# Gated cross-attention with a soft mixture-of-experts layer: scores in plain float32, head by head, one set of banks, at the end of each step

## The chip, the cores and the metric

One NeuronCore of one Trainium2 chip runs the whole program. The metric is the device time of one execution in microseconds (us), the median of three runs. Beside it stands one execution taken by the hardware profiler. Its span, from the first to the last instruction, is what the rows below are cut from.

## The reference

There are 8 batches of 256 tokens with 256 features, and for each batch a context of 120 rows with 128 features. The attention has 16 heads of 64 features. A mixture of 16 experts with 16 slots each follows. Cut to what matters:

```
x = x + tanh(g_xattn[0]) * xattn(layernorm(x), ctx, Wq, Wk, Wv, Wo, bo)
x = x + tanh(g_ffn[0])   * soft_moe(layernorm(x), gamma, beta, mu, scale, w1, b1, w2, b2)

# xattn
qh, kh, vh = heads(q @ Wq), heads(kv @ Wk), heads(kv @ Wv)      # 16 heads of 64
attn = softmax(einsum('bhnd,bhmd->bhnm', qh, kh) * 64 ** -0.5)  # 256 x 120 per head
out  = heads_joined(einsum('bhnm,bhmd->bhnd', attn, vh)) @ Wo + bo

# soft_moe
logits = einsum(unit(xn) * scale, unit(mu))                     # 256 tokens x 256 slots
dispatch, combine = softmax over tokens' experts, softmax over all slots
slot_in  = einsum(xn, dispatch);  h = gelu(slot_in @ w1 + b1);  slot_out = h @ w2 + b2
out = einsum(slot_out, combine)
```

## The kernel before

**Numbers.** TensorE has a fast mode for operands of type float32r that keeps only part of a float32. Most products here are made of three fast ones: each operand is written as a high part (`_h`, rounded by ScalarE's copy) and a low part (`_l`, the difference, made by VectorE's `split`), and `product` adds up high times high, high times low and low times high. Four kinds of matmul work on plain float32 instead: keys and values in `project` (lines 961 and 962), transposes, and the experts' two layers.

**Work.** Heads are handled in pairs, 8 pairs a batch, 64 in all. For a pair, TensorE projects queries, keys and values into one bank (`project`), ScalarE and VectorE split them (`proj_high`, `proj_low`), TensorE makes the scores (`score`), VectorE takes the maximum of each row (`maxima`), ScalarE makes the exponentials and their sums (`exps`), VectorE the reciprocals (`reciprocals`), GpSimd multiplies (`normalise`), TensorE transposes the probabilities (`transpose_prob`), ScalarE and VectorE split them (`probT_high`, `probT_low`), TensorE multiplies by the values (`attend`), and the result is split again (`attn_high`, `attn_low`). The two heads of a pair lie in partitions 0 to 63 and 64 to 127 of the queries. The keys are laid out with zeros between them (`k_h`, `k_l`: 128 rows by 240 columns), so that one matmul with 128 rows gives the scores of both heads for 128 tokens.

**Order.** Every engine runs its own written list, in order. The list is a loop over batches, and in it 8 steps, `p` = 0 to 7. A step does stages of different pairs, so that they overlap: on TensorE `project` for pair p+3, `score` for pair p+2, `transpose_prob` for pair p and `attend` for pair p-1. Between them stands work of the next batch (its normalisation, `norm1_stats`, `norm1`, `guess1`, and the transposes of x and context) and all of the previous batch's work after the attention: `output_projection` and `x1_stats` at p = 1, `x1_gamma`, `x1_hat` at p = 2, `square_sums`, `xn2T_high`, `xn2T_low`, `guess3`, `token_scale` at p = 3, `logits_scaled`, `disp_max` at p = 4, and so on. The helper `near(stage, b, p, lag, ...)` calls a stage for pair p + lag, of the neighbour batch where needed. `AHEAD` is 3 and `AHEAD_S` is 2. Semaphores count finished stages, and an engine waits on the counts it needs.

**Buffers.** The scores alternate between two banks, `scores_ps[p % 2]`, and `score` for pair g waits only for the exponentials of pair g-2. Probabilities, maxima and sums have two buffers each.

The orders that matter here are these, on VectorE and TensorE:

```
reciprocals(p+1); maxima(p+2); proj_low(p+3); probT_low(p); attn_low(p-1)     # VectorE, lines 838 to 868
project(p+3); score(p+2); transpose_prob(p); attend(p-1)                      # TensorE, lines 1081 to 1098
exps(p+1); proj_high(p+3); probT_high(p); attn_high(p-1)                      # ScalarE, lines 547 to 573
```

Of the kernel before, what the change touches and what calls it, by code (L numbers as in the profile page):

```python
# [34 lines left out]
def flamingo_layer(nc, x, ctx_kv, g_xattn, g_ffn, Wq, Wk, Wv, Wo, bo, ln_gamma, ln_beta, mu, scale,  # L35
# [21 lines left out]
    with ExitStack() as top:  # L57
# [9 lines left out]

        scores_ps = [bank(f"scores_ps{i}") for i in range(2)]
        proj_ps = [bank(f"proj_ps{i}") for i in range(2)]
# [7 lines left out]
        y_last_ps = proj_ps  # L77
        hid_ps = (scores_ps[0], scores_ps[1], probT_ps, attn_ps)
        so_ps = (proj_ps[0], proj_ps[1], scores_ps[0], scores_ps[1])
        back_ps = (probT_ps, attn_ps)  # L80
        mix_ps = scores_ps

# [52 lines left out]
        with ExitStack() as attention:  # L135
            wq_h = sb(attention, "wq_h", [P, DC, INNER], F32R)
            wq_l = sb(attention, "wq_l", [P, DC, INNER], F32R)
            wk = sb(attention, "wk", [P, INNER])
            wv = sb(attention, "wv", [P, INNER])
            ctx_in = sb(attention, "ctx_in", [M, KV])  # L140
            ctxT = sb(attention, "ctxT", [P, M])
            ctxT_next = sb(attention, "ctxT_next", [P, M])
            xn = sb(attention, "xn", [P, NT, D])
            xT_h = sb(attention, "xT_h", [P, DC, N], F32R)
            xT_l = sb(attention, "xT_l", [P, DC, N], F32R)
            q_h = sb(attention, "q_h", [P, QR, N], F32R)
            q_l = sb(attention, "q_l", [P, QR, N], F32R)

            k_h = sb(attention, "k_h", [P, QR, K2], F32R)
            k_l = sb(attention, "k_l", [P, QR, K2], F32R)  # L150

            v_h = sb(attention, "v_h", [M, VR, 2, P], F32R)
            v_l = sb(attention, "v_l", [M, VR, 2, P], F32R)
            prob = sb(attention, "prob", [P, 2, NT, 2, M])
# [127 lines left out]
        def _(pool):  # L282
# [19 lines left out]
            def normalise(b, p):  # L302
# [4 lines left out]
                pool.wait_ge(rec_ready, g + 1)  # L307
                pr = prob[:, r, :, :, :].rearrange("p t h m -> p (t h) m")
                nc.gpsimd.tensor_tensor(pr, pr, prob_rec[:, r, :].unsqueeze(2).broadcast_to([P, NT * 2, M]),  # L309
# [56 lines left out]
        def _(act):  # L366
# [32 lines left out]
            def proj_high(b, p):  # L399

                g, q, ps = 8 * b + p, p % QR, proj_ps[p % 2]
                act.wait_ge(proj_done, g + 1)
                wait(act, scores_done, g - QR + 1)
                wait(act, attn_done, g - VR + 1)
                copy(q_h[:, q, :], ps[:, 0:N], QK_SCALE)
                for h in range(2):
                    c = slice(h * HEAD, (h + 1) * HEAD)
                    copy(k_h[c, q, h * M:(h + 1) * M], ps[c, N:N + M])
                copy(v_cols(v_h, p), ps[0:M, N + M:N + M + P].rearrange("m (h d) -> m h d", h=2)).then_inc(projh_ready, 1)

            def exps(b, p):
# [4 lines left out]
                wait(act, rec_ready, g - 1)  # L416
                for t in range(NT):
                    for h in range(2):
                        j = 2 * t + h
                        last = nc.scalar.activation(prob[:, r, t, h, :], scores_ps[r][:, j * M:(j + 1) * M], ACT.Exp,  # L420
                                                    bias=neg_max[:, r, j:j + 1], accum_out=prob_sum[:, r, j:j + 1])
# [95 lines left out]
            nc.scalar.preload_act_table_set("natural_log_exp_and_others")  # L517
            act.wait_ge(zeros_ready, 4)
            proj_high(0, 0)
# [101 lines left out]
        def _(dve):  # L621
# [57 lines left out]
            def proj_low(b, p):  # L679
                g, q, ps = 8 * b + p, p % QR, proj_ps[p % 2]  # L680
                dve.wait_ge(projh_ready, g + 1)
                split(q_l[:, q, :], ps[:, 0:N], q_h[:, q, :], QK_SCALE)
                for h in range(2):
                    c = slice(h * HEAD, (h + 1) * HEAD)
                    m = slice(h * M, (h + 1) * M)
                    split(k_l[c, q, m], ps[c, N:N + M], k_h[c, q, m])
                split(v_cols(v_l, p), ps[0:M, N + M:N + M + P].rearrange("m (h d) -> m h d", h=2),
                      v_cols(v_h, p)).then_inc(projl_ready, 1)

            def maxima(b, p):  # L690
                g, r = 8 * b + p, p % 2
                dve.wait_ge(scores_done, g + 1)
                wait(dve, exp_done, g - 1)
                V.tensor_reduce(neg_max[:, r, :], scores_ps[r][:, 0:4 * M].rearrange("p (j m) -> p j m", m=M),  # L694
                                axis=AX.X, op=ALU.max, negate=True).then_inc(negmax_ready, 1)
# [104 lines left out]

            for t in (k_h, k_l):
                V.memset(t[:, :, :].rearrange("p r m -> p (r m)").bitcast(F32), 0.0).then_inc(zeros_ready, 1)
            norm1_stats(0, x0_loaded)
# [28 lines left out]
            def step_loop(b, first, last):  # L832
                for p in range(PAIRS):
# [10 lines left out]
                    if not first:  # L844
# [4 lines left out]
                        if p == 5:  # L849
                            disp_norm(b - 1)  # L850
                    near(maxima, b, p, AHEAD_S, first, last)
                    near(proj_low, b, p, AHEAD, first, last)
# [8 lines left out]
                    if not first:  # L861
# [4 lines left out]
                        if p == 4:  # L866
                            disp_max(b - 1)
                    near(attn_low, b, p, -1, first, last)
                    if not first:
                        if p == 5:  # L870
# [52 lines left out]
        def _(pe):  # L923
# [41 lines left out]
            def score(b, p):  # L965

                g, r, q = 8 * b + p, p % 2, p % QR
                pe.wait_ge(projl_ready, g + 1)
                wait(pe, exp_done, g - 1)
                for t in range(NT):  # L970
                    c = slice(t * P, (t + 1) * P)
                    last = product(scores_ps[r][:, t * K2:(t + 1) * K2],
                                   [(q_h[:, q, c], q_l[:, q, c], k_h[:, q, :], k_l[:, q, :])])
                last.then_inc(scores_done, 1)

            def transpose_prob(b, p):
# [3 lines left out]
                for h in range(2):  # L980
                    for t in range(NT):
                        o = h * N + t * P
                        last = nc.tensor.transpose(probT_ps[0:M, o:o + P], prob[:, r, t, h, :], ident[:, :])  # L983
                last.then_inc(probT_done, 1)
# [90 lines left out]
            def step_loop(b, first, last):  # L1075
                for p in range(PAIRS):
# [5 lines left out]
                    if not first and p == 1:  # L1082
                        output_projection(b - 1, 0, PAIRS // 2, not last)
                    near(score, b, p, AHEAD_S, first, last)
                    if not last and p == 0:
# [10 lines left out]
                    if not first and p == 1:  # L1096
                        output_projection(b - 1, PAIRS // 2, PAIRS)
                    near(attend, b, p, -1, first, last)
                    if not first and p == 4:
                        transpose_logits(b - 1)  # L1100
# [107 lines left out]
```

## Time and profile before

| | |
|---|---|
| device time, median of 3 runs | 390.43 us |
| the runs | 387.63 to 392.12 us |
| span of the profiled execution | 388.4 us |
| mean granted TensorE clock in it | 0.969 |
| busy: TensorE, VectorE, ScalarE, GpSimd | 333.2, 314.2, 288.9, 102.8 us |
| instructions | 8790 |

Busy time is the time in which at least one instruction of the engine is in flight. On TensorE, and to a lesser degree on the others, instructions overlap: the next one is issued before the last one has ended, so the distance of two starts says what an instruction costs its own engine, and its end says when another engine can go on. What lies outside the span (about 2 us between 388.4 and the median) is start and end of the execution. The attention of all batches takes the stretch from about 20 to 328 us, and the experts the rest.

### The profile page before, as it was taken

To read this page: it belongs to the slowest core of one execution; us is meant where nothing else is said; L and a number is where in the kernel's file an instruction comes from. 1 tells how busy PE (TensorE), PEld (TensorE's weight loads), DVE (VectorE), ACT (ScalarE), POOL (GpSimd) and SP (SyncE) were. 2 spreads that over 40 slices of the span, in tenths; PEclk is the share of its full clock that TensorE was granted. 3 is DMA by queue.
4 is the path that set the end of the run, shared out by engine and by line. 5 is a ranking of instruction groups with operands and counts; after the bars stand their busy time and mean duration, and the time that the engine had idled before them with its cause. 6 is when DMAs were issued, how large, how long until landed. Compare 5 with 4: busy or idle time off the path is not lost. (4 is left out here: it accounts for less than half of the span.)

```text
span 388.4 us, 8790 instructions
## 1 busy us (share of the span) xinstructions
PE 333.2 (86%) x2669; PEld 318.6 (82%) x2669; DVE 314.2 (81%) x906; ACT 288.9 (74%) x1159; POOL 102.8 (26%) x102
## 2 busy tenths in 40 slices
PE   1869889889988998899889988998899889359896
PEld 0769789789977997799779977997799779348796
DVE  5469798999899889988998899989996994740655
ACT  3779985999599959995999599959994894246121
POOL 7246252223122413241324132412231134100000
PEclk9989999999999999999999999999999899769989
DMA  7930000000000000000000000000000073000024
GB/s 234 294 100 3 2 7 2 1 3 9 1 3 0 8 0 0 0 6 0 0 0 6 0 0 0 0 0 0 0 0 3 0 161 58 3 1 0 2 81 137
DMA packets 10082, 10.90 MB, mean 28 GB/s; under 512 B 809, under 2 KB 9193, under 8 KB 10057
## 3 DMA queue, kind: packets, MB, share of 16 engines
q1 hardware_dynamic: 9578, 9.69, 8.9%
q0 software_dynamic: 208, 0.40, 0.6%
q10 hardware_dynamic: 272, 0.52, 0.4%
q8 instruction: 12, 0.20, 0.2%
q14 instruction: 12, 0.10, 0.1%
HBM read 8.51 MB, written 2.10 MB: 27 GB/s over the span
## 5 line engine op out<-in xcount | busy, mean ns | idle before, releaser
L309 POOL TENSOR_TENSOR prob<-prob,prob_rec 128x480 f32<-128x480 f32 x64 | 64.1, 1001 | 163.7 <-DVE prob_rec L711 163.7
L420 ACT ACTIVATE prob<-scores_ps,neg_max 128x120 f32<-128x120 f32 x256 | 89.0, 369 | 5.6 <-DVE neg_max L694 5.6
L420 ACT ACTIVATION_READ_ACCUMULATOR prob<-scores_ps,neg_max 128x1 f32 x256 | 55.2, 216 | 0.0
L930 PE MATMUL scores_ps<-k_h,q_h 128*128 128x240 f32 x128 | 40.3, 315 | 12.4 <-DVE v_l L627 10.3
L371 ACT ACTIVATE probT_h<-probT_ps 120x512 fp32r<-120x512 f32 x64 | 38.2, 597 | 10.6 <-PE probT_ps L983 10.5
L627 DVE TENSOR_TENSOR probT_l<-probT_ps,probT_h 120x512 fp32r<-120x512 f32 x64 | 43.6, 682 | 2.4 <-ACT probT_h L371 2.4
L930 PE MATMUL proj_ps<-xT_h,wq_h 128*128 128x256 f32 x128 | 39.3, 307 | 6.6 <-issue 3.5
L694 DVE TENSOR_REDUCE neg_max<-scores_ps 128x4 f32<-128x480 f32 x64 | 41.3, 646 | 4.0 <-PE scores_ps L930 3.6
L930 PE MATMUL attn_ps<-probT_h,v_h 120*128 120x256 f32 x128 | 41.0, 321 | 2.8 <-DVE attn_l L627 2.8
L371 ACT ACTIVATE attn_h<-attn_ps 128x256 fp32r<-128x256 f32 x64 | 24.6, 384 | 21.7 <-PE attn_ps L930 21.2
L983 PE MATMUL probT_ps<-ident,prob 128*120 128x128 f32 x256 | 39.5, 278 | 0.6 <-DVE probT_l L627 0.3
L930 PEld LDWEIGHTS scores_ps<-k_h,q_h 128*128 128x128 f32 x128 | 24.2, 189 | 15.3 <-DVE v_l L627 12.5
L930 PE MATMUL proj_ps<-xT_l,wq_h 128*128 128x256 f32 x128 | 36.5, 285 | 0.0
L930 PE MATMUL attn_ps<-probT_h,v_l 120*128 120x256 f32 x128 | 36.4, 284 | 0.0
L930 PE MATMUL attn_ps<-probT_l,v_h 120*128 120x256 f32 x128 | 36.4, 284 | 0.0
L930 PE MATMUL proj_ps<-xT_h,wq_l 128*128 128x256 f32 x128 | 36.3, 283 | 0.0
L627 DVE TENSOR_TENSOR k_l<-proj_ps,k_h 64x120 fp32r<-64x120 f32 x128 | 35.1, 274 | 0.8
L930 PE MATMUL scores_ps<-k_h,q_l 128*128 128x240 f32 x128 | 35.2, 275 | 0.0
L930 PE MATMUL scores_ps<-k_l,q_h 128*128 128x240 f32 x128 | 35.2, 275 | 0.0
L371 ACT ACTIVATE k_h<-proj_ps 64x120 fp32r<-64x120 f32 x128 | 34.2, 267 | 0.7
L628 DVE SCALAR_TENSOR_TENSOR q_l<-proj_ps,q_h 128x256 fp32r<-128x256 f32 x64 | 26.6, 416 | 9.6 <-ACT v_h L371 9.6
L930 PEld LDWEIGHTS proj_ps<-xT_h,wq_h 128*128 128x128 f32 x128 | 25.1, 196 | 8.8 <-issue 7.5
(179 smaller groups left out, 1103.6 us busy)
## 6 DMA issues: line engine op xcount, KB each, us to landing
out_dram<-out_t SPq DMA_DIRECT2D x8, 256.0 KB, 2.1
x_all<-in_x_dram SPq DMA_DIRECT2D x1, 1792.0 KB, 16.3
slot_in<-in_L_xattn_Wo_dram SPq DMA_DIRECT2D x1, 1024.0 KB, 18.5
w_t<-in_L_ffn_w_dram SPq DMA_DIRECT2D x1, 1024.0 KB
slot_in<-in_L_xattn_Wq_dram ACTq DMA_DIRECT2D x1, 512.0 KB, 4.7
wk<-in_L_xattn_Wk_dram SPq DMA_DIRECT2D x1, 512.0 KB, 5.8
wv<-in_L_xattn_Wv_dram SPq DMA_DIRECT2D x1, 512.0 KB, 7.4
slot_in<-in_L_xattn_Wq_dram SPq DMA_DIRECT2D x1, 512.0 KB, 11.3
```

The lines of the kernel that those rows point to most:

```text
L309: nc.gpsimd.tensor_tensor(pr, pr, prob_rec[:, r, :].unsqueeze(2).broadcast_to([P, NT * 2, M]), ALU.mult).then_inc(prob_ready, 1)
L371: return nc.scalar.activation(dst, src, ACT.Copy, scale=scale)
L420: last = nc.scalar.activation(prob[:, r, t, h, :], scores_ps[r][:, j * M:(j + 1) * M], ACT.Exp, bias=neg_max[:, r, j:j + 1], accum_out=pro ...
L627: return V.tensor_tensor(dst_l, src, dst_h.bitcast(F32), ALU.subtract)
L628: return V.scalar_tensor_tensor(dst_l, src, scale, dst_h.bitcast(F32), ALU.mult, ALU.subtract)
L694: V.tensor_reduce(neg_max[:, r, :], scores_ps[r][:, 0:4 * M].rearrange("p (j m) -> p j m", m=M), axis=AX.X, op=ALU.max, negate=True).then_ ...
L930: last = nc.tensor.matmul(o, lhs, rhs, start=start and i == 0, stop=stop and i == n - 1)
L983: last = nc.tensor.transpose(probT_ps[0:M, o:o + P], prob[:, r, t, h, :], ident[:, :])
```

## The change

The scores are no longer made of split operands. `proj_high` copies the queries and keys once each, as float32 (`q_t`, `k_t`), and `proj_low` splits only the values. `score` makes four matmuls, one for each head and each half of the tokens, with 64 rows and 120 columns. The heads go to two banks of one tensor, `scores_ps[:, 0]` and `scores_ps[:, 1]`, both used by every pair: `score` for pair g now waits for the exponentials of pair g-1. And in each step `score` moves behind `attend` on TensorE's list, and `maxima` behind `attn_low` on VectorE's. The probabilities are laid out by head and then by token half.

```diff
-        scores_ps = [bank(f"scores_ps{i}") for i in range(2)]
+        scores_ps = top.enter_context(nc.psum_tensor("scores_ps", [P, 2, 512], F32))
...
-            q_h = sb(attention, "q_h", [P, QR, N], F32R)
-            q_l = sb(attention, "q_l", [P, QR, N], F32R)
-
-            k_h = sb(attention, "k_h", [P, QR, K2], F32R)
-            k_l = sb(attention, "k_l", [P, QR, K2], F32R)
+            q_t = sb(attention, "q_t", [P, QR, N])
+            k_t = sb(attention, "k_t", [P, QR, M])
...
-                copy(q_h[:, q, :], ps[:, 0:N], QK_SCALE)
-                for h in range(2):
-                    c = slice(h * HEAD, (h + 1) * HEAD)
-                    copy(k_h[c, q, h * M:(h + 1) * M], ps[c, N:N + M])
+                copy(q_t[:, q, :], ps[:, 0:N], QK_SCALE)
+                copy(k_t[:, q, :], ps[:, N:N + M])
...
-                for t in range(NT):
-                    for h in range(2):
-                        j = 2 * t + h
-                        last = nc.scalar.activation(prob[:, r, t, h, :], scores_ps[r][:, j * M:(j + 1) * M], ACT.Exp,
+                for h in range(2):
+                    for t in range(NT):
+                        j = NT * h + t
+                        last = nc.scalar.activation(prob[:, r, h, t, :], scores_ps[:, h, t * M:(t + 1) * M], ACT.Exp,
...
-                split(q_l[:, q, :], ps[:, 0:N], q_h[:, q, :], QK_SCALE)
-                for h in range(2):
-                    c = slice(h * HEAD, (h + 1) * HEAD)
-                    m = slice(h * M, (h + 1) * M)
-                    split(k_l[c, q, m], ps[c, N:N + M], k_h[c, q, m])
...
-                V.tensor_reduce(neg_max[:, r, :], scores_ps[r][:, 0:4 * M].rearrange("p (j m) -> p j m", m=M),
+                V.tensor_reduce(neg_max[:, r, :], scores_ps[:, :, 0:K2].rearrange("p h (t m) -> p h t m", m=M),
...
-            for t in (k_h, k_l):
-                V.memset(t[:, :, :].rearrange("p r m -> p (r m)").bitcast(F32), 0.0).then_inc(zeros_ready, 1)
...
-                    near(maxima, b, p, AHEAD_S, first, last)
                     near(proj_low, b, p, AHEAD, first, last)
...
                     near(attn_low, b, p, -1, first, last)
+                    near(maxima, b, p, AHEAD_S, first, last)
...
-                pe.wait_ge(projl_ready, g + 1)
-                wait(pe, exp_done, g - 1)
-                for t in range(NT):
-                    c = slice(t * P, (t + 1) * P)
-                    last = product(scores_ps[r][:, t * K2:(t + 1) * K2],
-                                   [(q_h[:, q, c], q_l[:, q, c], k_h[:, q, :], k_l[:, q, :])])
+                g, q = 8 * b + p, p % QR
+                pe.wait_ge(projh_ready, g + 1)
+                wait(pe, exp_done, g)
+                for t in range(NT):
+                    for h in range(2):
+                        d = slice(h * HEAD, (h + 1) * HEAD)
+                        last = nc.tensor.matmul(scores_ps[:, h, t * M:(t + 1) * M], q_t[d, q, t * P:(t + 1) * P],
+                                                k_t[d, q, :], start=True, stop=True)
...
-                    near(score, b, p, AHEAD_S, first, last)
                     if not last and p == 0:
...
                     near(attend, b, p, -1, first, last)
+                    near(score, b, p, AHEAD_S, first, last)
```

How the rows stand on VectorE in step 2 of a batch that has both neighbours, before. `neg_max` is what `maxima` writes, `prob_rec` what `reciprocals` writes, and the two `xn` rows with `gamma` and `beta` are `x1_gamma` and `x1_hat`:

```order
L711 RECIPROCAL prob_rec<-prob_sum 128x4
L734 SCALAR_TENSOR_TENSOR xn<-x_all,mv,gamma 128x256 x2
L694 TENSOR_REDUCE neg_max<-scores_ps 128x4
L628 SCALAR_TENSOR_TENSOR q_l<-proj_ps,q_h 128x256
L627 TENSOR_TENSOR k_l<-proj_ps,k_h 64x120 x2
L627 TENSOR_TENSOR v_l<-proj_ps,v_h 120x2x64
L641 SCALAR_TENSOR_TENSOR nt<-nt 128x2
L642 TENSOR_TENSOR nt<-nt 128x2
L643 SCALAR_TENSOR_TENSOR nt<-nt 128x2
L742 SCALAR_TENSOR_TENSOR xn<-xn,nt,beta 128x256 x2
L627 TENSOR_TENSOR probT_l<-probT_ps,probT_h 120x512
L627 TENSOR_TENSOR attn_l<-attn_ps,attn_h 128x256
```

The same step on VectorE in the changed kernel:

```order
L701 RECIPROCAL prob_rec<-prob_sum 128x4
L724 SCALAR_TENSOR_TENSOR xn<-x_all,mv,gamma 128x256 x2
L622 TENSOR_TENSOR v_l<-proj_ps,v_h 120x2x64
L636 SCALAR_TENSOR_TENSOR nt<-nt 128x2
L637 TENSOR_TENSOR nt<-nt 128x2
L638 SCALAR_TENSOR_TENSOR nt<-nt 128x2
L732 SCALAR_TENSOR_TENSOR xn<-xn,nt,beta 128x256 x2
L622 TENSOR_TENSOR probT_l<-probT_ps,probT_h 120x512
L622 TENSOR_TENSOR attn_l<-attn_ps,attn_h 128x256
L684 TENSOR_REDUCE neg_max<-scores_ps 128x4
```

The reduction moved from the third place to the last of the step, behind the splits of the probabilities and of the attention's output, and the splits of queries and keys are gone.

TensorE in the same step, from the value projection on, before. `ident,prob` is `transpose_prob`, and `attn_ps` is written by `attend`:

```order
L962 MATMUL proj_ps<-wv,ctxT 120x128
L930 MATMUL scores_ps<-k_h,q_h 128x240
L930 MATMUL scores_ps<-k_l,q_h 128x240
L930 MATMUL scores_ps<-k_h,q_l 128x240
L930 MATMUL scores_ps<-k_h,q_h 128x240
L930 MATMUL scores_ps<-k_l,q_h 128x240
L930 MATMUL scores_ps<-k_h,q_l 128x240
L983 MATMUL probT_ps<-ident,prob 120x128 x4
L930 MATMUL attn_ps<-probT_h,v_h 128x256
L930 MATMUL attn_ps<-probT_l,v_h 128x256
L930 MATMUL attn_ps<-probT_h,v_l 128x256
```

And in the changed kernel:

```order
L950 MATMUL proj_ps<-wv,ctxT 120x128
L972 MATMUL probT_ps<-ident,prob 120x128 x4
L918 MATMUL attn_ps<-probT_h,v_h 128x256
L918 MATMUL attn_ps<-probT_l,v_h 128x256
L918 MATMUL attn_ps<-probT_h,v_l 128x256
L918 MATMUL attn_ps<-probT_h,v_h 128x256
L918 MATMUL attn_ps<-probT_l,v_h 128x256
L918 MATMUL attn_ps<-probT_h,v_l 128x256
L961 MATMUL scores_ps<-k_t,q_t 128x120 x4
L918 MATMUL proj_ps<-xT_h,wq_h 128x256
```

The six score matmuls became four and now stand behind the attention's product, right ahead of the next step's projection. ScalarE's list keeps its order.

## Rows read from the trace of the kernel before

**Rows 1.** Busy time by engine in one stretch of the steady state, clock, DMA

```profile
150.00:190.00 40.00, 36.84 (x306) 35.26 (x307) 36.91 (x111) 34.08 (x144) 10.52 (x10) 1.00 0.01 2
```

**Rows 2.** Waits from 70 to 310 us: us in total, times, longest

```profile
ACT prob L420 <- DVE neg_max L694: 2.6, 6, 0.5
```

**Rows 3.** Groups of instructions on VectorE: busy, mean ns, idle before

```profile
L628 DVE SCALAR_TENSOR_TENSOR q_l<-proj_ps,q_h 128x256 fp32r<-128x256 f32 x64 | 26.6, 416 | 9.6 <-ACT v_h L371 9.6
...
L627 DVE TENSOR_TENSOR k_l<-proj_ps,k_h 64x120 fp32r<-64x120 f32 x128 | 35.1, 274 | 0.8
```

**Rows 4.** ScalarE in order of time, steps 2 to 4: start, duration

```profile
147.37 0.36 ACT L420 ACTIVATE prob<-scores_ps,neg_max 128x120 f32<-128x120 f32 x1 [0.42 <-DVE neg_max L694]
...
152.86 0.34 ACT L420 ACTIVATE prob<-scores_ps,neg_max 128x120 f32<-128x120 f32 x1
...
154.11 0.21 ACT L420 ACTIVATION_READ_ACCUMULATOR prob<-scores_ps,neg_max 128x1 f32 x1
154.21 0.60 ACT L371 ACTIVATE xT_h<-misc_a 128x512 fp32r<-128x512 f32 x1
154.69 0.40 ACT L371 ACTIVATE q_h<-proj_ps 128x256 fp32r<-128x256 f32 x1
154.95 0.54 ACT L371 ACTIVATE k_h<-proj_ps 64x120 fp32r<-64x120 f32 x2
...
155.68 0.84 ACT L371 ACTIVATE logit<-misc_b,nt 128x256 f32<-128x256 f32 x2
```

**Rows 5.** VectorE in order of time, steps 2 and 3: start, duration

```profile
145.03 1.61 DVE L734 SCALAR_TENSOR_TENSOR xn<-x_all,mv,gamma 128x256 f32<-128x256 f32 x2
...
146.68 0.66 DVE L694 TENSOR_REDUCE neg_max<-scores_ps 128x4 f32<-128x480 f32 x1
...
148.37 0.15 DVE L641 SCALAR_TENSOR_TENSOR nt<-nt 128x2 f32<-128x2 f32 x1
...
149.74 0.68 DVE L627 TENSOR_TENSOR probT_l<-probT_ps,probT_h 120x512 fp32r<-120x512 f32 x1
...
150.34 0.42 DVE L627 TENSOR_TENSOR attn_l<-attn_ps,attn_h 128x256 fp32r<-128x256 f32 x1
150.67 0.17 DVE L711 RECIPROCAL prob_rec<-prob_sum 128x4 f32<-128x4 f32 x1
...
153.77 0.92 DVE L754 TENSOR_SCALAR nt<-nt 128x2 f32<-128x2 f32 x1
...
155.45 0.42 DVE L627 TENSOR_TENSOR attn_l<-attn_ps,attn_h 128x256 fp32r<-128x256 f32 x1
```

**Rows 6.** TensorE in order of time: a float32 projection, then the scores

```profile
152.45 0.38 PE L961 MATMUL proj_ps<-ctxT,wk 128*128 128x120 f32 x2
...
152.66 0.38 PE L962 MATMUL proj_ps<-wv,ctxT 128*120 128x128 f32 x2
```

**Rows 7.** VectorE in step 1, behind the output projection

```profile
142.52 0.48 DVE L720 SCALAR_TENSOR_TENSOR x_all<-misc_a,tanhs,x_all 128x256 f32 x1 [1.06 <-PE misc_b L930]
...
144.58 0.42 DVE L627 TENSOR_TENSOR attn_l<-attn_ps,attn_h 128x256 fp32r<-128x256 f32 x1
```

**Rows 8.** First exponential of pairs 2, 9, 57 and 63 of the 64

```profile
27.01 0.35 ACT L420 ACTIVATE prob<-scores_ps,neg_max 128x120 f32<-128x120 f32 x1
...
53.51 0.35 ACT L420 ACTIVATE prob<-scores_ps,neg_max 128x120 f32<-128x120 f32 x1
...
289.23 0.35 ACT L420 ACTIVATE prob<-scores_ps,neg_max 128x120 f32<-128x120 f32 x1
...
319.60 0.36 ACT L420 ACTIVATE prob<-scores_ps,neg_max 128x120 f32<-128x120 f32 x1 [0.24 <-DVE neg_max L694]
```

**Rows 9.** Batch 7, steps 3 and 4: first exponentials, and the clock between

```profile
304.57 0.36 ACT L420 ACTIVATE prob<-scores_ps,neg_max 128x120 f32<-128x120 f32 x1 [0.42 <-DVE neg_max L694]
...
310.99 0.34 ACT L420 ACTIVATE prob<-scores_ps,neg_max 128x120 f32<-128x120 f32 x1
...
308.00:310.00 2.00, 2.00 (x11) 2.00 (x11) 1.97 (x8) 1.51 (x3) 0.00 (x0) 0.50 0.00 0
```

More of the change, by code:

```diff
@@ L77, in flamingo_layer @@
         y_last_ps = proj_ps
-        hid_ps = (scores_ps[0], scores_ps[1], probT_ps, attn_ps)
-        so_ps = (proj_ps[0], proj_ps[1], scores_ps[0], scores_ps[1])
+        mix_ps = (scores_ps[:, 0, :], scores_ps[:, 1, :])
+        hid_ps = (mix_ps[0], mix_ps[1], probT_ps, attn_ps)
+        so_ps = (proj_ps[0], proj_ps[1], mix_ps[0], mix_ps[1])
         back_ps = (probT_ps, attn_ps)
-        mix_ps = scores_ps
         x_all = sb(top, "x_all", [P, B, NT, D])
@@ L145, in flamingo_layer @@
             xT_l = sb(attention, "xT_l", [P, DC, N], F32R)
-            q_h = sb(attention, "q_h", [P, QR, N], F32R)
-            q_l = sb(attention, "q_l", [P, QR, N], F32R)
-            k_h = sb(attention, "k_h", [P, QR, K2], F32R)
-            k_l = sb(attention, "k_l", [P, QR, K2], F32R)
+            q_t = sb(attention, "q_t", [P, QR, N])
+            k_t = sb(attention, "k_t", [P, QR, M])
             v_h = sb(attention, "v_h", [M, VR, 2, P], F32R)
             v_l = sb(attention, "v_l", [M, VR, 2, P], F32R)
-            prob = sb(attention, "prob", [P, 2, NT, 2, M])
+            prob = sb(attention, "prob", [P, 2, 2, NT, M])
             probT_h = sb(attention, "probT_h", [M, 2, 2 * N], F32R)
@@ L307, in normalise @@
                 pool.wait_ge(rec_ready, g + 1)
-                pr = prob[:, r, :, :, :].rearrange("p t h m -> p (t h) m")
+                pr = prob[:, r, :, :, :].rearrange("p h t m -> p (h t) m")
                 nc.gpsimd.tensor_tensor(pr, pr, prob_rec[:, r, :].unsqueeze(2).broadcast_to([P, NT * 2, M]),
@@ L517, in _ @@
             nc.scalar.preload_act_table_set("natural_log_exp_and_others")
-            act.wait_ge(zeros_ready, 4)
+            act.wait_ge(zeros_ready, 2)
             proj_high(0, 0)
@@ L679, in proj_low @@
             def proj_low(b, p):
-                g, q, ps = 8 * b + p, p % QR, proj_ps[p % 2]
+                g, ps = 8 * b + p, proj_ps[p % 2]
                 dve.wait_ge(projh_ready, g + 1)
-                split(q_l[:, q, :], ps[:, 0:N], q_h[:, q, :], QK_SCALE)
-                for h in range(2):
-                    c = slice(h * HEAD, (h + 1) * HEAD)
-                    m = slice(h * M, (h + 1) * M)
-                    split(k_l[c, q, m], ps[c, N:N + M], k_h[c, q, m])
                 split(v_cols(v_l, p), ps[0:M, N + M:N + M + P].rearrange("m (h d) -> m h d", h=2),
@@ L965, in score @@
             def score(b, p):
-                g, r, q = 8 * b + p, p % 2, p % QR
-                pe.wait_ge(projl_ready, g + 1)
-                wait(pe, exp_done, g - 1)
+                g, q = 8 * b + p, p % QR
+                pe.wait_ge(projh_ready, g + 1)
+                wait(pe, exp_done, g)
                 for t in range(NT):
-                    c = slice(t * P, (t + 1) * P)
-                    last = product(scores_ps[r][:, t * K2:(t + 1) * K2],
-                                   [(q_h[:, q, c], q_l[:, q, c], k_h[:, q, :], k_l[:, q, :])])
+                    for h in range(2):
+                        d = slice(h * HEAD, (h + 1) * HEAD)
+                        last = nc.tensor.matmul(scores_ps[:, h, t * M:(t + 1) * M], q_t[d, q, t * P:(t + 1) * P],
+                                                k_t[d, q, :], start=True, stop=True)
                 last.then_inc(scores_done, 1)
@@ L982, in transpose_prob @@
                         o = h * N + t * P
-                        last = nc.tensor.transpose(probT_ps[0:M, o:o + P], prob[:, r, t, h, :], ident[:, :])
+                        last = nc.tensor.transpose(probT_ps[0:M, o:o + P], prob[:, r, h, t, :], ident[:, :])
                 last.then_inc(probT_done, 1)
```

## Prediction

> **What bounds the kernel now.** I read the busy time of one stretch first. In the steady state no engine stands out: TensorE is busy 36.84 of 40 us, VectorE 36.91, ScalarE 34.08 [rows 1]. Next the rhythm: from the first exponential of pair 9 to that of pair 57 there are six batches, and they take 289.23 - 53.51 = 235.7 us [rows 8], 39.3 us a batch or 4.9 us a step. Then the waits. ScalarE waits for the maxima in only one step of eight, 2.6 us in 240 us [rows 2]. So today the loop that runs from the scores over the maxima and the exponentials to the next scores is hidden: the scores are made early in a step, in a bank of their own, and their maxima stand ahead of the long VectorE work. VectorE and TensorE are limited by the amount of their work. The question is whether that loop is still hidden when scores and maxima come last.
>
> **What goes away.** Per pair VectorE loses one split of queries, 0.416 us, and two of keys, 0.274 each [rows 3]. That is 0.96 us by durations, and some 0.9 by distance of starts, or 7.2 us a batch. ScalarE makes one key copy instead of two, which together last 0.54 [rows 4]: 0.27 less. TensorE's score group: before, six fast matmuls; [rows 1] have 306 in 36.84 us, so 0.12 each, 0.72. After, four float32 ones of 120 columns. The float32 key projection of that size starts 0.21 before the next instruction [rows 6], so four take 0.84, and 0.42 if the two heads run side by side. I take 0.84. All this counts only if work sets the pace. The zeroing of `k_h` and `k_l` at the start lies beside the first loads, nothing.
>
> **What the new order makes.** Let T be the start of the exponentials of pair p+1, the first thing ScalarE does in step p. They need the maxima, and those are now the last thing VectorE did in step p-1, behind `attn_low`. Follow both lists from T:
>
> - ScalarE: the four exponentials take 154.21 - 152.86 = 1.35, and their last sum is out at 154.32, 1.46 after T [rows 4]. The copies of queries, keys and values: 155.68 - 154.69 = 0.99, less one key copy, 0.72. Then `probT_high`; a 512-wide copy like it lasts 0.60 and holds ScalarE for 0.48 (154.21 to 154.69) [rows 4].
> - VectorE can only do the reciprocals (from T + 1.49) and the value split meanwhile. `probT_low` waits for `probT_high`: T + 2.67, with 0.03 for each hand-over. That figure is the gap between the end of a reduction, 146.68 + 0.66 = 147.34 [rows 5], and the exponential that waited for it, 147.37 [rows 4].
> - Then `probT_low` 0.60 (149.74 to 150.34), `attn_low` 0.33 (to 150.67), `maxima` 0.66, hand-over 0.03 [rows 5]. The next exponentials start.
>
> Sum: 1.35 + 0.72 + 0.60 + 0.03 + 0.60 + 0.33 + 0.66 + 0.03 = 4.3 us for a step with nothing else in it. In it ScalarE stands still for about 1.5 us at its end and VectorE for as long during the exponentials. That alone is still below today's 4.9. But what was spread over idle time before now lies on the chain, if it stands on VectorE behind the reciprocals or on ScalarE ahead of `probT_high`. Step by step:
>
> - p = 0: `norm1_stats` after the reciprocals, then `guess1` on ScalarE ahead of `probT_high`. The statistics are those of `x1_stats` (144.58 - 142.52 = 2.06 [rows 7]) without two evictions of about 0.4: 1.25. The two tiny activations I put at 0.4. 1.46 + 0.03 + 0.13 + 1.25 + 0.4 + 0.03 + 0.60 and the last 1.65: 5.5.
> - p = 1: TensorE sets it, as now. From the end of the score group of step 0 (T + 1.49 + 0.84) it has a projection (1.1), 48 matmuls of the output projection at 0.12 (5.8) and four transposes (0.5), then `x1_stats` 2.06 with 0.1 of waiting, then 0.33 + 0.66 + 0.03: 12.9 after T of step 0, so 7.4 for this step.
> - p = 2: VectorE does reciprocals, `x1_gamma` 1.65 (145.03 to 146.68), the value split 0.2, `x1_hat` 1.37 (148.37 to 149.74), then the usual end [rows 5]: 1.46 + 0.16 + 1.65 + 0.2 + 1.37 + 1.6 = 6.5.
> - p = 3: `token_scale` waits for `guess3`, which is last on ScalarE: 1.35 + 0.72, square sums 0.8, two copies and `xn2_high` at 0.48 each, `attn_high` 0.27, two tiny activations 0.4: 5.0. Then `token_scale` 1.68 (153.77 to 155.45) [rows 5] and 1.0: 7.8.
> - p = 4: the plain chain with `xT_high` 0.48, `logits_scaled` 0.7 [rows 4] and `disp_max` 0.6: 6.1.
> - p = 5: `disp_exp` 0.9, `disp_norm` 1.4, both sized by like rows: 5.6.
> - p = 6: plain, 4.3. `disp_low` and `comb_norm` fall under the exponentials.
> - p = 7: `combT_high` 0.48 and `combT_low`, partly covered: 5.1.
>
> Together 5.5 + 7.4 + 6.5 + 7.8 + 6.1 + 5.6 + 4.3 + 5.1 = 48.3 us a batch against 39.3: +9.0, six times +54.
>
> Batch 0 has no previous batch. Its seven steps after the first exponential of pair 2 take 53.51 - 27.01 = 26.5 now [rows 8]. With the chain, 7 x 4.3 plus 0.5 for `xT_high` is 30.7. The first step waits for a load before and after and ends about 0.6 later: +4.8. Batch 7 has no next one. Its six steps to pair 63 take 319.60 - 289.23 = 30.4 [rows 8], and 4.3 + 8.6 + 6.5 + 7.8 + 5.6 + 5.4 = 38.2 after (step 1 longer, since step 0 is shorter and TensorE's work isn't): +7.8. The rest is unchanged. Sum: 54 + 4.8 + 7.8 = **+66.6 us**, against the span of 388.4. I take the 2 us around it as unchanged and add it to the median: 457.0.
>
> The new wait on TensorE, `score` for the exponentials of the pair before, has the next `project` behind it. It ends at T + 1.49, the scores at 2.3, the projection at 3.5. ScalarE wants that at 4.3 + 1.35. So the wait, and whether a score group takes 0.42 or 0.84, costs nothing outside step 1. But it leaves TensorE idle for about 1.3 us in each step, and there the clock comes in. In batch 7 a step with such gaps ran at a granted clock of 0.50, the lower level of 1.2 GHz, and took 310.99 - 304.57 = 6.42 [rows 9] where step 3 takes 152.86 - 147.37 = 5.49 otherwise [rows 4]: 0.93 for one fall. In the new loop such a fall costs between nothing (where 0.4 to 2 us of slack cover it) and that. I take the middle once a batch, 0.47 x 7 = 3.3. **Forecast: 460 us.**
>
> The Trainium skill (TensorE: Matmul & The Clock Gate, "HAM oscillation — how this bites in real kernels") says that idle stretches between bursts of matmuls send the gate back to half rate, so that each burst starts cold. [Rows 9] agree.
>
> **Rivals.**
> Clock (0.13): TensorE falls to 0.50 in most steps, not once a batch. Then its work, 0.9 of a 4.9 us step at full clock, doubles where it falls until it is busy again. At two or three falls of 0.93 in each of seven batches it is +13 to +20 over 457: 470 to 480. For it: the gaps in every step. Against: [rows 1] show gaps too, at clock 1.00, and a doubled TensorE has no gaps, so it warms again.
> Shorter chain (0.07): small pieces that I put in series overlap, or `token_scale` and `x1_gamma` are shorter (both rows hold a stretch that looks like waiting: 0.92 for a tile of two columns [rows 5]). Up to 1 us in four steps of each batch: 436 to 448.
> Faster (0.04): work, not the chain, sets the pace, as it would if VectorE reached `maxima` long before ScalarE reached `exps`. Then VectorE's 0.9 per pair is gained until TensorE binds at 36.8/40 of a batch, 36.2 us: 3.1 less in each of seven batches, 368 us. It decides from the point where the chain is shorter than TensorE's 4.5 us a step. The plain chain is (4.3), but only one step in eight is plain.
> The Trainium skill (TensorE: Matmul & The Clock Gate, "Part 3: Packing small matmuls — row/col tiling") has matmuls in different row groups run at the same time. It would make this rival's time some 15 us lower and mine no different; no row here shows it.
> No change (0.02): gains and new waits cancel; nothing in the sums points there.
>
> **How the numbers follow.** Forecast 0.74 (448 to 470), the others as given. The range of 440 to 480 leaves out the faster case and the ends of the others. Faster by over 1%: 0.04; within 1%, about what a measurement can tell from no change: 0.02; slower: 0.94.
>
> **What would show it.** ScalarE's idle time ahead of the exponentials, put down to the maxima, rises from 2.6 us to 50 us or more over the run (about 1.3 a step), and VectorE's ahead of the reciprocals, put down to the exponentials, to about as much. Plain steps (p = 6) are 4.3 us from exponential to exponential, step 2 6.5, step 3 7.8, step 1 7.4. Busy time of VectorE falls by some 60 us and its share below 60%. TensorE shows gaps ahead of the scores that end with the exponentials. I am wrong if the maxima start right behind a long `attn_low` queue without ScalarE waiting, if the batch takes under 45 us, or if TensorE's wait for splits and not the chain ends the steps.

## Result, and the profile after

The changed kernel takes 459.69 us, the median of four runs (454.77 to 460.93), against 391.27 us for the kernel before (387.63 to 392.22). The ratio is 1.174, with a 95% interval of 1.165 to 1.183: 17% slower, where 460 had been forecast. The profiled execution is the run of 454.77 us; its span is 453.0 us and its mean granted TensorE clock 0.928, against 388.4 us and 0.969.

The same stretch as [rows 1], columns as there: busy time of TensorE, its weight loads, VectorE, ScalarE and GpSimd, clock, DMA.

```profile
150.00:190.00 40.00, 32.16 (x261) 29.12 (x261) 24.84 (x70) 23.71 (x105) 9.56 (x9) 0.96 0.01 2
```

VectorE fell from 36.91 to 24.84 of 40 us, ScalarE from 34.08 to 23.71. Part of that is work that is gone; most of it is standing still. The waits from 70 to 370 us, with the total, the number and the longest, say for what. The first row answers to [rows 2], where it was 2.6 us:

```profile
ACT prob L415 <- DVE neg_max L684: 83.8, 48, 3.4
DVE prob_rec L701 <- ACT prob L415: 60.2, 50, 1.5
...
PE scores_ps L961 <- ACT prob L415: 29.8, 37, 1.1
```

ScalarE waits in every step for the maxima, VectorE for the exponentials, TensorE for the exponentials. That is a loop with one piece of work going round. Here is a plain step of it (p = 6), in order of time, with start, duration, and the idle time ahead in brackets. ScalarE first:

```profile
143.88 0.36 ACT L415 ACTIVATE prob<-scores_ps,neg_max 128x120 f32<-128x120 f32 x1 [0.41 <-DVE neg_max L684]
...
145.14 0.22 ACT L415 ACTIVATION_READ_ACCUMULATOR prob<-scores_ps,neg_max 128x1 f32 x1
145.23 0.40 ACT L368 ACTIVATE q_t<-proj_ps 128x256 f32<-128x256 f32 x1
145.49 0.29 ACT L368 ACTIVATE k_t<-proj_ps 128x120 f32<-128x120 f32 x1
145.64 0.31 ACT L368 ACTIVATE v_h<-proj_ps 120x128 fp32r<-120x128 f32 x1
145.80 0.64 ACT L368 ACTIVATE probT_h<-probT_ps 120x512 fp32r<-120x512 f32 x1
...
148.23 0.36 ACT L415 ACTIVATE prob<-scores_ps,neg_max 128x120 f32<-128x120 f32 x1 [1.03 <-DVE neg_max L684]
```

And VectorE and TensorE in the same step:

```profile
145.39 0.18 DVE L701 RECIPROCAL prob_rec<-prob_sum 128x4 f32<-128x4 f32 x1 [0.82 <-ACT prob L415]
...
145.50 0.71 PE L961 MATMUL scores_ps<-k_t,q_t 64*128 64x120 f32 x8 [0.52 <-ACT prob L415]
...
145.99 0.29 DVE L622 TENSOR_TENSOR v_l<-proj_ps,v_h 120x128 fp32r<-120x128 f32 x1 [0.42 <-ACT v_h L368]
...
146.47 0.69 DVE L622 TENSOR_TENSOR probT_l<-probT_ps,probT_h 120x512 fp32r<-120x512 f32 x1 [0.20 <-ACT probT_h L368]
...
147.08 0.41 DVE L622 TENSOR_TENSOR attn_l<-attn_ps,attn_h 128x256 fp32r<-128x256 f32 x1
...
147.41 0.65 DVE L684 TENSOR_REDUCE neg_max<-scores_ps 128x4 f32<-128x480 f32 x1
```

Read it as a relay. Exponentials from 143.88, copies from 145.23, `probT_high` from 145.80 to 146.44, `probT_low` from 146.47, `attn_low` from 147.08, maxima from 147.41 to 148.06, and ScalarE, which had nothing to do, starts again. (Its first exponential is shown at 148.23, 0.17 behind the maxima; in other steps the distance is 0.03 to 0.06.) The scores for the next maxima were ready at 146.21, 1.2 us before VectorE came to them. From start to start the step takes 4.35 us.

A whole batch, by the start of the first exponential of each step:

```profile
153.24 0.36 ACT L415 ACTIVATE prob<-scores_ps,neg_max 128x120 f32<-128x120 f32 x1 [0.34 <-DVE neg_max L684]
...
158.81 0.36 ACT L415 ACTIVATE prob<-scores_ps,neg_max 128x120 f32<-128x120 f32 x1 [1.38 <-DVE neg_max L684]
...
166.32 0.36 ACT L415 ACTIVATE prob<-scores_ps,neg_max 128x120 f32<-128x120 f32 x1 [2.11 <-DVE neg_max L684]
...
172.86 0.36 ACT L415 ACTIVATE prob<-scores_ps,neg_max 128x120 f32<-128x120 f32 x1 [3.38 <-DVE neg_max L684]
...
181.13 0.36 ACT L415 ACTIVATE prob<-scores_ps,neg_max 128x120 f32<-128x120 f32 x1 [3.31 <-DVE neg_max L684]
...
187.16 0.36 ACT L415 ACTIVATE prob<-scores_ps,neg_max 128x120 f32<-128x120 f32 x1 [1.78 <-DVE neg_max L684]
...
192.29 0.36 ACT L415 ACTIVATE prob<-scores_ps,neg_max 128x120 f32<-128x120 f32 x1 [0.40 <-DVE neg_max L684]
...
196.64 0.36 ACT L415 ACTIVATE prob<-scores_ps,neg_max 128x120 f32<-128x120 f32 x1 [1.02 <-DVE neg_max L684]
```

The differences, with the eighth from 196.64 to the next batch's 201.65:

| step | 0 | 1 | 2 | 3 | 4 | 5 | 6 | 7 | batch |
|---|---|---|---|---|---|---|---|---|---|
| worked out ahead | 5.5 | 7.4 | 6.5 | 7.8 | 6.1 | 5.6 | 4.3 | 5.1 | 48.3 |
| measured | 5.57 | 7.51 | 6.54 | 8.27 | 6.03 | 5.13 | 4.35 | 5.01 | 48.41 |

### The profile page after: what moved, and what is told of

Its sections match the earlier page's. It is cut to its first block and busy times, and to the rows that moved or that the text cites. A ratio compares the mean times of both kernels' runs of the same rounds, so it can differ in the third digit from the quotient of the medians.

```text
span 453.0 us, 8801 instructions
## 1 busy us (share of the span) xinstructions
PE 359.8 (79%) x2797; PEld 325.9 (72%) x2797; DVE 266.7 (59%) x712; ACT 267.5 (59%) x1095; POOL 102.7 (23%) x102
## 5 line engine op out<-in xcount | busy, mean ns | idle before, releaser
L961 PE MATMUL scores_ps<-k_t,q_t 64*128 64x120 f32 x512 | 48.2, 307 | 38.0 <-ACT prob L415 38.0
L961 PEld LDWEIGHTS scores_ps<-k_t,q_t 64*128 64x128 f32 x512 | 37.1, 198 | 48.9 <-issue 46.9
L701 DVE RECIPROCAL prob_rec<-prob_sum 128x4 f32<-128x4 f32 x64 | 11.4, 177 | 72.8 <-ACT prob L415 72.8
L415 ACT ACTIVATION_READ_ACCUMULATOR prob<-scores_ps,neg_max 128x1 f32 x256 | 51.9, 203 | 0.0
L972 PE MATMUL probT_ps<-ident,prob 128*120 128x128 f32 x256 | 42.3, 291 | 7.3 <-POOL prob L306 6.5
L918 PE MATMUL proj_ps<-xT_h,wq_h 128*128 128x256 f32 x128 | 44.8, 350 | 3.3 <-issue 1.5
L972 PEld LDWEIGHTS probT_ps<-ident,prob 128*120 128x120 f32 x256 | 31.9, 148 | 11.0 <-POOL prob L306 8.2
L918 PE MATMUL proj_ps<-xT_h,wq_l 128*128 128x256 f32 x128 | 38.2, 298 | 0.0
L918 PE MATMUL attn_ps<-probT_h,v_l 120*128 120x256 f32 x128 | 36.8, 287 | 0.0
L622 DVE TENSOR_TENSOR v_l<-proj_ps,v_h 120x128 fp32r<-120x128 f32 x64 | 18.5, 289 | 21.5 <-ACT v_h L368 20.9
L918 PEld LDWEIGHTS attn_ps<-probT_h,v_h 120*128 120x128 f32 x128 | 25.6, 200 | 4.8 <-issue 4.8
L622 DVE TENSOR_TENSOR attn_l<-attn_ps,attn_h 128x256 fp32r<-128x256 f32 x64 | 26.5, 414 | 1.6 <-ACT attn_h L368 1.6
```

The costliest lines, as they stand in the source:

```text
L415: last = nc.scalar.activation(prob[:, r, h, t, :], scores_ps[:, h, t * M:(t + 1) * M], ACT.Exp, bias=neg_max[:, r, j:j + 1], accum_out=pro ...
L622: return V.tensor_tensor(dst_l, src, dst_h.bitcast(F32), ALU.subtract)
L701: V.reciprocal(prob_rec[:, r, :], prob_sum[:, r, :]).then_inc(rec_ready, 1)
L918: last = nc.tensor.matmul(o, lhs, rhs, start=start and i == 0, stop=stop and i == n - 1)
L961: last = nc.tensor.matmul(scores_ps[:, h, t * M:(t + 1) * M], q_t[d, q, t * P:(t + 1) * P], k_t[d, q, :], start=True, stop=True)
```

## Experiments

Three things changed at once: the order in the step, the number of score banks, and the kind of the score matmuls with the splits that go with it. The runs take them apart. "Before" was run beside each set and had medians of 389.8 to 391.2 us.

**Order alone.** The kernel before, with the two calls moved as in the change.

```diff
-                    near(maxima, b, p, AHEAD_S, first, last)
                     near(proj_low, b, p, AHEAD, first, last)
...
                     near(attn_low, b, p, -1, first, last)
+                    near(maxima, b, p, AHEAD_S, first, last)
...
-                    near(score, b, p, AHEAD_S, first, last)
...
                     near(attend, b, p, -1, first, last)
+                    near(score, b, p, AHEAD_S, first, last)
```

> The kernel before with nothing changed but the two places: score behind attend on TensorE, maxima behind attn_low on VectorE. Split scores and two alternating banks stay. Chain theory (the order alone makes the loss): with the splits of queries and keys back on VectorE (1.1 us behind the value copy) the plain step is 1.35 + 0.99 + 0.1 + 1.11 + 0.60 + 0.33 + 0.66 + 0.06 = 5.2 us, a batch about 53 against 48.5 in the changed kernel: 485 to 505 us. Rival (the loss comes from the scores having no second set of banks): the banks alternate here, so at most 400. Rival (the float32 matmuls with 64 rows are dear): none of them here, so at most 400.

Measured: 494.26 us, ratio 1.263 [1.252, 1.274]. The order alone costs 104 us, more than the whole change, and with two banks and split scores. Both rivals fall. Its waits from 80 to 320 us have the same pair on top among ScalarE and VectorE:

```profile
ACT prob L420 <- DVE neg_max L694: 83.6, 36, 3.9
...
DVE prob_rec L711 <- ACT prob L420: 41.4, 35, 1.6
```

**The changed kernel in the old order.** The opposite edit, on the changed kernel.

```diff
+                    near(maxima, b, p, AHEAD_S, first, last)
                     near(proj_low, b, p, AHEAD, first, last)
...
-                    near(maxima, b, p, AHEAD_S, first, last)
...
+                    near(score, b, p, AHEAD_S, first, last)
                     if not last and p == 0:
                         transpose_ctx(b + 1)
...
-                    near(score, b, p, AHEAD_S, first, last)
```

> The changed kernel with score and maxima back at their old places in the step. Float32 scores, one set of banks, one copy each of queries and keys stay. Chain theory: the maxima come about 2.9 us after the exponentials' start, before ScalarE needs them; the pace is ScalarE's copies behind TensorE's transposes, 3.7 us in a plain step, a batch 37 to 40: 365 to 395 us. Rival (missing second set of banks): stays above 430. Rival (float32 matmuls): stays above 430.

Measured: 421.75 us, 1.077 [1.068, 1.086]. The order gives back 38 of the 69 us, but the kernel stays 31 us behind the one before, and 365 to 395 had been expected. The estimate missed a second loop. These are its waits from 80 to 320 us:

```profile
PE scores_ps L961 <- ACT prob L415: 35.2, 33, 1.5
ACT probT_h L368 <- PE probT_ps L972: 23.0, 22, 2.2
DVE prob_rec L701 <- ACT prob L415: 19.5, 17, 2.5
DVE neg_max L684 <- PE scores_ps L961: 16.3, 17, 1.5
```

TensorE stops at the scores until the exponentials of the pair before are out. The transposes stand behind them, `probT_high` waits for the transposes, and ScalarE's next exponentials stand behind `probT_high`. The run with one set of banks in the kernel before, below, tests whether that is what does it.

**Only maxima moved back.** The same edit, its first half (VectorE) alone.

> The changed kernel with only maxima back at its old place; score stays last on TensorE. Chain theory: score group ends 2.1 us after the exponentials' start, maxima 0.75 later, so the next exponentials can start at 2.9 to 3.3; TensorE's work (36 a batch) is next: 360 to 385 us, and at most what the old order gives. If the place of score mattered as much as that of maxima, it would stay above 420.

Measured: 409.96 us, 1.050 [1.041, 1.059]: slower than expected, but 50 us of the 69 are undone by one line on VectorE. The wait for maxima on ScalarE fell to 19.8 us in the stretch from 80 to 320 us (68.9 there in the changed kernel). What is left is read from the largest wait of VectorE in the same stretch:

```profile
DVE neg_max L684 <- PE scores_ps L961: 59.3, 30, 6.5
```

VectorE now stands at the reduction until TensorE reaches the scores at the end of its step, 5.0 us in step 1 of most batches and 6.5 in that of the last, with the splits behind it. I had taken from the plain step that it never waits there long.

**Only score moved back.** The second half (TensorE) alone.

> The changed kernel with only score back at its old place; maxima stays last on VectorE. Chain theory: the chain over attn_low and maxima stays, and the transposes now stand behind the scores, which wait for the exponentials, so probT_high starts some 0.6 us later: 460 to 500 us. If it were score's place that costs, it would fall to 400 or less.

Measured: 536.39 us, 1.370 [1.358, 1.381]. The sign is as expected, the size is not: +77 us on the changed kernel where 40 at most were expected. A plain step shows both loops tied into one:

```profile
176.62 0.36 ACT L415 ACTIVATE prob<-scores_ps,neg_max 128x120 f32<-128x120 f32 x1 [0.18 <-DVE neg_max L684]
...
178.24 0.71 PE L961 MATMUL scores_ps<-k_t,q_t 64*128 64x120 f32 x8 [1.62 <-ACT prob L415]
178.88 0.65 PE L972 MATMUL probT_ps<-ident,prob 128*120 128x128 f32 x4
...
179.57 0.60 ACT L368 ACTIVATE probT_h<-probT_ps 120x512 fp32r<-120x512 f32 x1 [0.87 <-PE probT_ps L972]
...
181.96 0.36 ACT L415 ACTIVATE prob<-scores_ps,neg_max 128x120 f32<-128x120 f32 x1 [0.80 <-DVE neg_max L684]
```

Exponentials, scores, transposes, `probT_high`, `probT_low`, `attn_low`, maxima, all in series: 5.34 us, 0.99 more than the changed kernel, not 0.6. In the steps with more work it is worse, since that work now lies between the same links. Its mean granted clock was 0.86.

**One set of banks in the kernel before.**

```diff
-                wait(pe, exp_done, g - 1)
+                wait(pe, exp_done, g)
```

> The kernel before with one number changed: score for pair g waits for the exponentials of pair g-1, not g-2, as if there were one set of banks. Order and split scores stay. The first four runs left the old order with float32 scores at 422 us, above the kernel before, which my chain did not give. Theory now: with score early and one set of banks, TensorE stops until the exponentials are out and the transposes stand behind it, so ScalarE's next step closes a second loop; the split scores (0.72 against 0.64) and the splits on VectorE change little: 415 to 440 us. Rival (the float32 scores themselves cost those 31 us): they are not in here, so 388 to 396.

Measured: 426.03 us, 1.093 [1.088, 1.098]. In the old order, waiting as if there were one set of banks costs 36 us, and the float32 scores are not in this kernel. Its waits from 80 to 320 us have the same stop on TensorE:

```profile
PE scores_ps L930 <- ACT prob L420: 36.2, 34, 1.5
```

**Maxima one place earlier.** The changed kernel.

```diff
-                    near(attn_low, b, p, -1, first, last)
                     near(maxima, b, p, AHEAD_S, first, last)
+                    near(attn_low, b, p, -1, first, last)
```

> The changed kernel with maxima one place earlier on VectorE, ahead of attn_low instead of behind it. Chain theory: attn_low's 0.33 us leaves the chain in every step, 64 x 0.33 = 21 us: 436 to 443 us. Rival (what counts is only the one set of banks and TensorE's wait for the exponentials): no change, 455 to 462.

Measured: 440.98 us, 1.131 [1.124, 1.138]: 18.7 us less than 459.69, 0.29 a step. The plain step went from 4.35 to 4.02, exactly the 0.33 of `attn_low`. This is the sharpest test of the chain, as one instruction was swapped with its neighbour and nothing else. The plain step, by its two ends:

```profile
183.59 0.36 ACT L415 ACTIVATE prob<-scores_ps,neg_max 128x120 f32<-128x120 f32 x1
...
187.61 0.36 ACT L415 ACTIVATE prob<-scores_ps,neg_max 128x120 f32<-128x120 f32 x1 [0.69 <-DVE neg_max L684]
```

**Score group twice.** The changed kernel.

```diff
-                for t in range(NT):
+                for t in (0, 1, 0, 1):
```

> The changed kernel, each score group issued twice into the same banks (8 float32 matmuls instead of 4, same result). Chain theory: there is room for it behind the exponentials in every step but p = 1, so 0.5 to 0.6 us a batch, 4 to 5 us, less what a busier TensorE gains by its clock (up to 6): 455 to 466 us. Rival (the float32 scores lie on the loop): 64 x 0.5 = 32 more, about 490.

Measured: 462.23 us, 1.186 [1.177, 1.194], 2.5 us more than the changed kernel, whose interval it overlaps. Twice the score matmuls are all but free there: a plain step stays at 4.35, and step 1, which TensorE sets, goes from 7.5 to 8.0. The granted clock of the profiled execution rose from 0.928 to 0.944.

**Float32 scores with two banks, old order.** On the kernel before; `k_h` stays padded with zeros, so each half is still one matmul over both heads.

```diff
-            q_h = sb(attention, "q_h", [P, QR, N], F32R)
-            q_l = sb(attention, "q_l", [P, QR, N], F32R)
+            q_h = sb(attention, "q_h", [P, QR, N])
...
-            k_h = sb(attention, "k_h", [P, QR, K2], F32R)
-            k_l = sb(attention, "k_l", [P, QR, K2], F32R)
+            k_h = sb(attention, "k_h", [P, QR, K2])
...
-                split(q_l[:, q, :], ps[:, 0:N], q_h[:, q, :], QK_SCALE)
-                for h in range(2):
-                    c = slice(h * HEAD, (h + 1) * HEAD)
-                    m = slice(h * M, (h + 1) * M)
-                    split(k_l[c, q, m], ps[c, N:N + M], k_h[c, q, m])
...
-                pe.wait_ge(projl_ready, g + 1)
+                pe.wait_ge(projh_ready, g + 1)
...
-                    last = product(scores_ps[r][:, t * K2:(t + 1) * K2],
-                                   [(q_h[:, q, c], q_l[:, q, c], k_h[:, q, :], k_l[:, q, :])])
+                    last = nc.tensor.matmul(scores_ps[r][:, t * K2:(t + 1) * K2], q_h[:, q, c], k_h[:, q, :],
+                                            start=True, stop=True)
```

> The kernel before with float32 scores alone: one float32 matmul of 128 rows by 240 columns per token half on the zero-padded keys, no splits of queries and keys; old order and two alternating banks stay. If order and banks make the whole loss, VectorE's 0.9 us per pair is a gain here until TensorE binds at about 36 us a batch plus its waits: 370 to 385 us. Rival (float32 scores cost): 390 or more.

Measured: 383.06 us, 0.982 [0.977, 0.987]. It is the only version that beats the kernel before, by 6.8 us: under 2%, but with its whole interval below 1. The stretch of [rows 1] in it:

```profile
150.00:190.00 40.00, 38.38 (x296) 36.01 (x294) 31.60 (x90) 34.63 (x148) 11.37 (x11) 1.00 0.01 2
```

VectorE is relieved (31.60 against 36.91), and TensorE is now the fullest engine at 38.38 of 40 us. So 0.9 us less on VectorE per pair, 58 us over the run, brings only 7. Step by step, steps 3, 4, 5 and 7 became 0.2 to 0.6 us shorter. The plain step did not (3.55 against 3.57): in both kernels ScalarE works through it without a gap. Step 1, where TensorE makes the output projection, became 0.3 longer. Which engine sets each of these steps is read from the traces; no run tested it.

**The same with the late order.** The kernel of the run before, with the two calls moved as in the first diff of this section.

> The float32 kernel of the run before (zero-padded keys, two alternating banks), with score and maxima last in each step. It is the changed kernel but for the second set of banks, 128-row matmuls and one more key copy on ScalarE. Chain theory: the second bank is worth nothing here, since the exponentials of pair g-1 are out long before score g's turn in most steps; the key copy adds 0.27 to the chain of each step: 459.7 + 64 x 0.27 = 477, with half of it hidden in steps set by TensorE or VectorE: 462 to 480 us. Rival (one set of banks costs some 30 us in any order, as it did in the old one): 430 to 445.

Measured: 465.05 us, 1.190 [1.183, 1.197]. A second set of banks is worth little once scores and maxima are last: this kernel has it and is 5 us slower than the changed one. Two things cancel in that number. Steps 3 to 7 are each 0.4 us longer (the plain step 4.74), with one more key copy on ScalarE in the chain. Step 1 is 0.85 shorter, 6.66 against 7.51. There TensorE sets the pace, and in step 0 it reached the scores 0.4 us after the first exponential (157.80 against 157.41) and did not wait, where the changed kernel waited for the exponentials and began 1.6 us after (154.86 against 153.24). So one set of banks costs some 0.85 us a batch here and 1.5 in the last (8.75 against 7.22), 6 to 7 us over the run. That is an estimate from the steps; no run has two sets of banks and a single key copy.

The kernels side by side:

| order in the step | score banks | scores | us |
|---|---|---|---|
| old | two sets | split | 390 (before) |
| old | two sets | float32 | 383 |
| old | one set | split | 426 |
| old | one set | float32 | 422 |
| scores and maxima last | two sets | split | 494 |
| scores and maxima last | two sets | float32 | 465 |
| scores and maxima last | one set | float32 | 460 (the change) |
| scores and maxima last, each score group twice | one set | float32 | 462 |
| scores last, maxima ahead of `attn_low` | one set | float32 | 441 |
| scores last, maxima at their old place | one set | float32 | 410 |
| maxima last, scores at their old place | one set | float32 | 536 |

The three parts don't add up: on the kernel before, the order alone costs 104 us, waiting as for one set of banks 36, and float32 scores bring 7, but together they cost 69. What one part costs depends on which loop the others leave longest.

## Why the prediction was right, and where it missed

- **The loop that closes.** Right, and shown: the order alone makes the loss (494 us), undoing its half on VectorE takes 50 of 69 us away, and one instruction taken out of the chain shortens the plain step by its own 0.33 us. The chain was forecast at 4.3 us and is 4.35. Two errors cancel in that: the three copies of queries, keys and values hold ScalarE for 0.57 us (145.23 to 145.80), not 0.72, and in this step the exponentials start 0.17 behind the maxima, not 0.03. Where the hand-over is short, as in batch 0, a plain step takes 4.21 to 4.22.
- **What goes away.** The gain is real only where work sets the pace: 7 us with the old order and two banks. In the late order it shows too, for another reason: the splits stood in the chain, and 494 - 465 = 29 us is what they cost there. VectorE's busy time fell by 47.5 us (266.7 against 314.2), where I had said some 60. Removed groups sum to 61.7 [rows 3], but their ends had overlapped with neighbours, and what is left stands apart and is counted whole. That explanation wasn't tested.
- **What bounded the kernel before.** The prediction names VectorE and TensorE. In the plain step it was ScalarE, which ran from 163.06 to the next first exponential at 166.63 without a gap. The forecast doesn't rest on this, as the new chain is longer.
- **Step by step.** Six of the eight are within 0.15 us; steps 3 and 5 are not. Step 3 is 0.5 longer: `token_scale` took 2.27 us, not 1.68, as shown below (and its terms as written add up to 7.7, not 7.8). Step 5 is 0.5 shorter: `disp_norm` took 0.6 us (189.78 to 190.39), not 1.4, and ended before `probT_high` did (190.64), so it isn't on the chain at all, and the step is a plain one plus the 0.9 of `disp_exp`.
- **First and last batch.** Batch 0's seven steps took 56.61 - 26.56 = 30.1 us (30.7 worked out, with the copies 0.15 too long in each); but they began 0.45 earlier than [rows 8], not 0.6 later, so +3.1 instead of +4.8. Batch 7's six took 385.26 - 347.16 = 38.1 (38.2).
- **The clock.** The term of 3.3 us is not borne out by the profiled execution. The clock does fall once in each middle batch, from step 4 into step 5. But how long it stayed at 0.50 made next to no difference: in the batch from 153.24 it was some 3 us (185.3 to 188.5), and steps 4 and 5 took 6.03 + 5.13; in the batch from 250.16 it was nearly 7 us (280.7 to 287.5), and they took 6.12 + 5.12. With the score group twice there is a step 4 at full clock, 6.04 us, and one with the fall inside it (184.5 to 187.8), 6.40. So where the traces show it, a fall cost between nothing and 0.4 us. Over the four runs lower clocks went with longer times, from 454.77 us at 0.928 to 460.93 at 0.911, so between runs up to 6 us go with it; whether the clock is the cause wasn't tested. The span of the profiled execution is 64.6 above the one before, against a sum of 66.6 without the clock term. That the median hit 460 to within a microsecond is partly luck: the clock's term stands for something that the profiled execution hardly shows, and the other three runs are 4 to 6 us longer than it for a reason that stays open.
- **The new wait.** "It costs nothing outside step 1" holds for the late order, and in step 1 it costs the 0.85 us that the last run shows. The length of the score group costs little too (462 with twice as many). I didn't say that in the old order the same wait costs 36 us, and my estimates for the second and third run fell for it.
- **The rival "faster"** needed work to set the pace. The kernel with the old order and two banks is that rival, at 383 us rather than the 368 I gave. A batch takes 38.4 us there, not 36.2: TensorE is busy for some 36.8 of them (38.38 of 40), as the float32 scores are longer than the split ones, and 1.6 of idle time stay.

## What to carry to other kernels

With in-order queues, find the loop that carries one item through several engines, and add up its links from the end of the list to the start of the next: if that sum nears the step's time, each place in the lists is worth its full duration. Freeing an engine of work does nothing while its queue stands still for another. Where a stage has one buffer, what stands behind it in the writer's queue matters more than the wait itself: one set of banks cost 36 us with the transposes behind the scores, and by the estimate above 6 to 7 with the scores last.

## What the runs showed of the hardware

**Two heads in different rows of the array overlap, but each such group pays a fixed price.** A float32 matmul of 120 columns takes 0.21 us of TensorE's time [rows 6], so four would take 0.84. Here is the changed kernel with its four 64-row matmuls, from the last fast matmul ahead of them to the second behind:

```profile
163.51 0.28 PE L918 MATMUL attn_ps<-probT_h,v_l 120*128 120x256 f32 x1
163.72 0.71 PE L961 MATMUL scores_ps<-k_t,q_t 64*128 64x120 f32 x8
164.36 0.39 PE L918 MATMUL proj_ps<-xT_h,wq_h 128*128 128x256 f32 x1
164.59 0.28 PE L918 MATMUL proj_ps<-xT_l,wq_h 128*128 128x256 f32 x1
```

And here the last run of the experiments, with two 128-row matmuls of 240 columns on the zero-padded keys in their place:

```profile
166.55 0.29 PE L922 MATMUL attn_ps<-probT_h,v_l 120*128 120x256 f32 x1
166.68 0.97 PE L964 MATMUL scores_ps<-k_h,q_h 128*128 128x240 f32 x4
167.31 0.46 PE L922 MATMUL proj_ps<-xT_h,wq_h 128*128 128x256 f32 x1
167.61 0.28 PE L922 MATMUL proj_ps<-xT_l,wq_h 128*128 128x256 f32 x1
```

The stretches are 1.08 and 1.06 us long. Less two fast matmuls at 0.12, the scores take 0.84 and 0.82: the 64-row form gains nothing. In the run with each score group issued twice, the same stretch is 1.52 (165.29 to 166.81), so another four cost only 0.44, nearly the 0.42 of two heads side by side. The other 0.4 is paid once a group. The Trainium skill (TensorEngine Tiling (Array Packing), "Tiling Modes") says that a change of tiling mode drains the engine, and these numbers agree with it; no run shows what else may be in the 0.4.

**A tiny VectorE operation can wait for a whole GpSimd operation, inside its own duration.** Step 3 of the changed kernel, VectorE and GpSimd:

```profile
177.85 0.77 DVE L744 TENSOR_SCALAR nt<-nt 128x2 f32<-128x2 f32 x1 [0.32 <-ACT nt L374]
178.65 0.90 DVE L636 SCALAR_TENSOR_TENSOR nt<-nt 128x2 f32<-128x2 f32 x1
...
177.30 1.29 POOL L319 TENSOR_TENSOR xn_l<-xn,xn_h 128x512 fp32r<-128x512 f32 x1 [8.03 <-ACT xn_h L368]
178.56 0.99 POOL L306 TENSOR_TENSOR prob<-prob,prob_rec 128x480 f32<-128x480 f32 x1
```

Both operations on two columns end within 0.03 us of a GpSimd operation (178.62 and 178.59, 179.55 and 179.55), and the ones around them take 0.16. The Trainium skill (SBUF — State Buffer, "SBUF: two separate sides") describes a port pair that GpSimd and some kinds of VectorE instruction hold one at a time for the whole instruction; the trace agrees. It isn't so for all kinds: in the plain step above, `v_low` and `probT_low`, which read one operand from a bank that TensorE wrote, started while a GpSimd operation ran (145.71 to 146.70) and took 0.29 and 0.69 us as elsewhere. No run took the GpSimd work away.
